# Sparse-attention layer on eight cores: head products in column tiles, query projections of three batches in row tiles, one of them issued before the masks

**Profiler page.** One profiled execution on the slowest core, in us unless ns is written; L12 is line 12 of the kernel. 1 busy time (PEld: TensorE's weight loads), 2 busy tenths in 40 slices (PEclk: granted clock), 3 DMA queues, 4 the chain that ended last, 5 costly groups with the idle time before them and its releaser, 6 DMA issues.

```text
span 192.0 us, 4193 instructions; the slowest of 8 cores (190.8 to 192.0 us)
## 1 busy us (share of the span) xinstructions
PE 179.2 (93%) x1499; PEld 143.2 (75%) x1499; DVE 153.0 (80%) x372; ACT 128.2 (67%) x281; POOL 49.3 (26%) x54
## 2 busy tenths in 40 slices
PE   6867789999999999989899899999999999999993
PEld 6744449998889999964232789898898887789662
DVE  2589947219999999999999638978899899989753
ACT  2145824128887277879989889799986876578610
POOL 8000000000000091299897345543700000000000
PEclk9999999999999999999999999999999999999999
DMA  6999956998995029969433040000000000000001
GB/s 137 292 290 387 374 193 255 372 327 197 336 331 213 0 73 329 288 229 286 196 126 120 29 126 0 3 2 0 3 2 3 0 3 0 2 3 2 3 0 55
DMA packets 7668, 26.83 MB, mean 140 GB/s; under 512 B 1248, under 2 KB 2528, under 8 KB 6496
## 3 DMA queue, kind: packets, MB, share of 16 engines
q1 hardware_dynamic: 7648, 26.56, 42.5%
HBM read 26.17 MB, written 0.39 MB: 138 GB/s over the span
## 4 chain that ended last, share of the span: by engine, by line
PE 76%; ACT 10%; DVE 7%; DMA 4%; issue 2%; SPq 0%; ACTq 0%
PE ps L962 66%; PE ps L1209 9%; DMA xreg<-in_x 4%; ACT Qh L496 2%; DVE small L731 2%; ACT treg L496 1%; ACT ireg L620 1%; ACT treg L615 1%; PE ps L1229 1%; ACT xreg L510 1%; PE ps L987 1%; DVE Sm L905 1%; ACT Wc L496 1%; DVE xreg L750 0%; DVE pairw L946 0%
## 5 line engine op out<-in xcount | busy, mean ns | idle before, releaser
L496 ACT ACTIVATE treg<-ps 128x384 f16<-128x384 f32 (+4 forms) x56 | 26.8, 501 | 9.8 <-PE ps L1209 6.3
L905 DVE CUSTOM_DVE_ANT_0 Sm<-ps,xreg 128x128 f32<-128x128 f32 (+7 forms) x32 | 24.0, 752 | 6.3 <-PE ps L962 4.5
L661 ACT ACTIVATE treg<-Sm,nmax 128x128 f32<-128x128 f32 (+7 forms) x32 | 24.7, 772 | 4.0 <-PE ps L1209 3.4
L928 DVE TENSOR_TENSOR treg<-ps,treg 128x384 f16<-128x384 f32 (+3 forms) x48 | 25.8, 546 | 1.3 <-ACT treg L496 1.2
L1209 PE MATMUL ps<-ident,treg 128*128 128x128 f32 x144 | 22.5, 277 | 0.2 <-ACT treg L661 0.2
L962 PEld LDWEIGHTS ps<-Vhl,treg 128*128 128x128 f16 x432 | 17.3, 98 | 5.5 <-issue 4.4
L962 PE MATMUL ps<-Vhl,treg 128*128 128x64 f16 x432 | 19.7, 193 | 0.5 <-DVE On L913 0.5
L873 DVE MAX8 top<-acc 128x8 f32<-128x1024 f32 x16 | 19.6, 1226 | 0.5
L875 DVE MATCH_REPLACE8 acc<-top,acc 128x1024 f32<-128x1024 f32 x16 | 19.3, 1208 | 0.0
L962 PE MATMUL ps<-KTh,Qh 128*128 128x512 f32 (+3 forms) x48 | 19.1, 398 | 0.0
L962 PE MATMUL ps<-KTl,Qh 128*128 128x512 f32 (+3 forms) x48 | 17.7, 368 | 0.0
(11 more groups left out here) (178 smaller groups left out, 366.2 us busy)
## 6 DMA issues: line engine op xcount, KB each, us to landing
ireg<-in_iqw SPq DMA_DIRECT2D x4, 1024.0 KB, 15.0
hreg<-in_headw SPq DMA_DIRECT2D x4, 1024.0 KB, 9.7
ireg<-in_vow SPq DMA_DIRECT2D x5, 576.0 KB, 10.9
spare<-in_vow SPq DMA_DIRECT2D x5, 576.0 KB, 12.1
xreg<-in_x SPq DMA_DIRECT2D x4, 512.0 KB, 9.4
pairw<-in_pairw SPq DMA_DIRECT2D x4, 512.0 KB, 11.4
hreg<-in_vow SPq DMA_DIRECT2D x3, 576.0 KB, 7.9
xreg<-in_WbT SPq DMA_DIRECT2D x1, 1024.0 KB, 14.3
```

Of the source, the lines that this page charges most:

```text
L496: return nc.scalar.activation(out, in_, ACT.Copy)
L661: nc.scalar.activation(Pr[i % 2][:, 0:n], Sm2[i % 2][:, 0:n], ACT.Exp, bias=nmax[:, i:i + 1], scale=-1.0, accum_out=den[:, i:i + 1]).then_ ...
L905: V.tensor_tensor_reduce(Sm2[i % 2][:, 0:n], src, mrep[:, mask_at(b):mask_at(b) + n], -SCALE, 3.0e38, ALU.add, ALU.min, nmax[:, i:i + 1]). ...
L928: V.tensor_tensor(PTl[:, n % NBUF, 0:nb * P], ps[:, BANK["turn", n], 0:nb * P], PTh[:, n % NBUF, 0:nb * P], ALU.subtract).then_inc(s_lo, 1)
```

**Old kernel.**

| what | value |
|---|---|
| time, median of 3 runs | 193.75 us |
| profiled execution's own time | 193.81 us |
| its span, slowest core (all: 190.8 to 192.0) | 192.0 us |
| TensorE busy | 179.2 us, 93% |
| VectorE busy | 153.0 us, 80% |
| ScalarE busy | 128.2 us, 67% |
| GpSimd busy | 49.3 us, 26% |
| TensorE share of the chain that ended last | 76% |
| granted TensorE clock, mean of the eight cores | 0.998 to 1.000 |

**Reference program.**

```python
xn = layernorm(x)
q_lat = rmsnorm(xn @ q_a_w, q_a_norm_w)                      # rank 192
q = (q_lat @ q_b_w)  -> 32 heads x (128 nope + 64 rope)
ckv = xn @ kv_a_w; kv_lat, k_pe = ckv[..., :64], ckv[..., 64:]
kv = rmsnorm(kv_lat, kv_a_norm_w) @ kv_b_w -> k_nope, v per head
q_pe, k_pe = rope(q_pe), rope(k_pe)
scores = (q_nope . k_nope + q_pe . k_pe) * 192 ** -0.5
idx_scores = sum over 16 heads of iw * relu(iq . ik), causal  # the indexer
mask = top 128 of idx_scores per row, and causal
out = softmax(where(mask, scores, -inf)) @ v @ o_w
ffn = xn @ W_base.T + b_base + top-2 LoRA experts
return x + out * silu(ffn)
```

**Modification.** It does five things. The first 128 rows of each head product become two column tiles of 64. The projections of batches 0, 1 and 2 are made by `both_queries`, in which the 64-row second half of the rope projection sits in rows 64 to 127 and that of the latent projection in rows 0 to 63, issued in turn. Batch 2 is projected before the masks, and `rope.2` and `latent.2` leave `PE_ORDER`. The key norms are made one top-k round earlier, with the square root ahead of the copies of batch 1. The order of products, copies, the first half of the ffn and the PSUM banks is rearranged.

```diff
@@ PE_ORDER, ACT_ORDER
-    rope.2 mask.0 mask.1 mask.2 score.0 mask.3 score.1 mask.4 turn.0 mask.5 score.2 latent.2 turn.1 turn.2 score.3
+    mask.0 mask.1 mask.2 score.0 mask.3 score.1 mask.4 turn.0 mask.5 score.2 turn.1 turn.2 score.3
...
-    mask.0 mask.1 mask.2 exp.0 mask.3 mask.4 turn.0 exp.1 latent.2 exp.2 mask.5 turn.1 high.2 turn.2 turn.3 exp.3
+    latent.2 mask.0 mask.1 mask.2 exp.0 mask.3 mask.4 turn.0 exp.1 exp.2 mask.5 turn.1 high.2 turn.2 turn.3 exp.3
...
-        CB, PB = (6, 6, 7, 7), (7, 1, 7, 7)
-        VOB = [7] + [(7, 0, 1)[p % 3] for p in range(NPAIR - 1)]
+        CB, PB = (6, 6, 3, 7), (7, 1, 7, 7)
+        VOB = [7] + [(2, 0, 1)[p % 3] for p in range(NPAIR - 1)]
...
-            copy(qT[0:Q2, 1, :], ps[0:Q2, 0, P:2 * P]).then_inc(s_qtc, 1)
+            for k in range(2):
+                copy(qT[k * Q2:(k + 1) * Q2, 1, :], ps[0:Q2, 0, P:2 * P]).then_inc(s_qtc, 1)
@@ scalar
             products(0)
-            products(1)
             act.wait_ge(s_kms, 1)
             nc.scalar.activation(small[:, 224:232], small[:, 216:224], ACT.Sqrt).then_inc(s_krt, 1)
+            products(1)
...
-            rope_queries(0)
             act.wait_ge(s_wkcol, 64)
             vo_products(0, VOB[0])
+            rope_queries(0)
             whole_and_high_keys(0)
             whole_and_high_keys(1)
-            latent_queries(1)
-            high_latent_queries(1)
             whole_and_high_keys(2)
             act.wait_ge(s_ffn, 1)
             copy(zbuf, ps[:, FFNB, :]).then_inc(s_zc, 1)
+            vo_products(1, VOB[1])
             whole_and_high_keys(3)
-            for p in range(1, ROPE_AFTER):
+            latent_queries(1)
+            high_latent_queries(1)
+            for p in range(2, ROPE_AFTER):
@@ vector: the mean squares after round 2 (was 3), the reciprocal after round 3 (was 4)
-                if k == 3:
+                if k == 2:
...
-                if k == 4:
+                if k == 3:
@@ tensor
                 for h in range(BH):
-                    mm(ps[:, WCB[b % 2][0], h * KVR:(h + 1) * KVR], w[:, h, 0:P], w[:, h, QR:QR + KVR])
+                    for a in range(2):
+                        half = slice(a * KVR, (a + 1) * KVR)
+                        mm(ps[half, WCB[b % 2][0], h * KVR:(h + 1) * KVR], w[:, h, half], w[:, h, QR:QR + KVR])
...
+            def both_queries(b):
+
+                w, wc = pairw[:, b % 2], Wc[:, b % 2]
+                pe.wait_ge(s_pairw[b % 2], 16 * (b // 2 + 1))
+                pe.wait_ge(s_wcc, 3 * (b + 1))
+                if b == 1:
+                    pe.wait_ge(s_ckvc, 2)
+                    pe.wait_ge(s_cf, 1)
+                elif b == 2:
+                    pe.wait_ge(s_voc, 1)
+                    pe.wait_ge(s_ktf, 2)
+                for p in range(BP):
+                    cols = slice(p * P, (p + 1) * P)
+                    mm(ps[:, PB[b], cols], w[:, 0, cols], qT[:, 0, :], p == 0, False)
+                    mm(ps[:, CB[b], cols], wc[:, 0, cols], qT[:, 0, :], p == 0, False)
+                for p in range(BP):
+                    cols = slice(p * P, (p + 1) * P)
+                    rope = mm(ps[:, PB[b], cols], w[Q2:P, 1, cols], qT[Q2:P, 1, :], False, p == BP - 1)
+                    latent = mm(ps[:, CB[b], cols], wc[0:Q2, 1, cols], qT[0:Q2, 1, :], False, p == BP - 1)
+                rope.then_inc(s_pe, 1)
+                latent.then_inc(s_c, 1)
+
             products(0)
             products(1)
-            pe.wait_ge(s_zero, 2)
-            rope_queries(0)
-            latent_queries(0)
-            rope_queries(1)
-            latent_queries(1)
+            pe.wait_ge(s_zero, 1)
+            both_queries(0)
             products(2)
+            both_queries(1)
             products(3)
             early_vo_products(0, 1)
 
+            def ffn(lo, hi):
+                for c in range(lo, hi):
+                    mm(ps[:, FFNB, :], xoT[:, c, :], WbT[:, c, :], c == 0, False)
+
+            pe.wait_ge(s_wb, 48)
+            pe.wait_ge(s_ckvc, 1)
+            ffn(0, 2)
             pe.wait_ge(s_krope, 1)
...
-            pe.wait_ge(s_wb, 48)
-            pe.wait_ge(s_ckvc, 1)
-            for c in range(HC):
-                mm(ps[:, FFNB, :], xoT[:, c, :], WbT[:, c, :], c == 0, False)
+            ffn(2, HC)
             mm(ps[:, FFNB, :], hwT[:, :], loraB, False, True).then_inc(s_ffn, 1)
             early_vo_products(1, EARLY_PAIRS)
+            both_queries(2)
...
                     if i == 0:
+                        pe.wait_ge(s_voc, 14)
...
+                    else:
+                        pe.wait_ge(s_cf, 3)
@@ host: the second half of the rope columns in rows 64 to 127
-    pairw[:, :, 0], pairw[:, :Q2, 1] = qpe[:, :P], qpe[:, P:]
+    pairw[:, :, 0], pairw[:, Q2:, 1] = qpe[:, :P], qpe[:, P:]
```

More of the change, by code:

```diff
@@ L415, in _ @@
             link(G.memset(acc[0:HALF, 512:S], FUTURE))
-            G.memset(qT[Q2:P, 1, :], 0.0).then_inc(s_zero, 1)
+            G.memset(Wc[Q2:P, :, 1, :], 0.0).then_inc(s_zero, 1)
             pool.wait_ge(s_zero, 1)
-            G.memset(Wc[Q2:P, :, 1, :], 0.0).then_inc(s_zero, 1)
-            pool.wait_ge(s_zero, 2)
             def low_queries(b, part, full, s_high, s_low):
@@ L1049, in _ @@
             pe.wait_ge(s_kvw, 16)
-            pe.wait_ge(s_qtc, 3)
+            pe.wait_ge(s_qtc, 4)
             pe.wait_ge(s_iql, 4)
@@ L1083, in rope_queries @@
                 pe.wait_ge(s_pairw[b % 2], 16 * (b // 2 + 1))
[L1084 to L1089, removed]
+                pe.wait_ge(s_rot, 6)
                 project(PB[b], pairw[:, b % 2]).then_inc(s_pe, 1)
@@ L1093, in latent_queries @@
                 pe.wait_ge(s_wcc, 3 * (b + 1))
[L1094 to L1097, removed]
+                pe.wait_ge(s_rot, 8)
                 project(CB[b], Wc[:, b % 2]).then_inc(s_c, 1)
@@ L1113, in early_vo_products @@
                         pe.wait_ge(s_zc, 1)
+                    elif VOB[p] == KTB[0]:
+                        pe.wait_ge(s_ktf, 1)
                     else:
```

**Forecast.** VectorE's top-k rounds were to bound the kernel up to the masks, TensorE behind them almost to the end. A mask stage some 0.9 us sooner made 0.9 to 1.1 us in sum: 192.8 us, 8 in 10 between 191.7 and 194.2.

**Outcome.** The kernel now needs 0.64% more time.

The changed kernel took 195.06 us (median of 13 executions, 194.18 to 196.59), against 193.75 us for the kernel before (13 executions): ratio 1.0064, 95% interval 1.004 to 1.0088. It is slower by 1.3 us, where 192.8 us had been forecast.

What follows compares the result with a forecast made beforehand.

Steps and rivals of the forecast that it cites:

- side case: Masks to third score: idle TensorE's clock falls to 1.2 GHz, 3 us of work takes twice as long, 195.5 us; slower 0.15.
- the sum: Whole kernel: mask stage about 0.9 us sooner, later work as before; 0.9 to 1.1 us gained, about 192.8 us.
- two idle stretches: Around the masks: TensorE idle for about 3 us and 2 us, longer than any in the earlier trace.
- The price of a fall: From the masks to the third score: 3 us of work takes twice as long at 1.2 GHz.
- What TensorE saves: Ahead of the masks: head products 2.4 us less, projections 1.0 us a batch, and a 0.88 us wait gone.
- The row tiles: Projections of three batches: 1.0 us saved in each if the two row tiles overlap fully.
- The gain at the masks: Mask stage: begins some 0.9 us sooner, as VectorE's masks end at 107.5 us and the first mask matmul began at 108.15.
- `latent.2` and the work behind: Behind the third score: removing its 1.9 us is hardly worth anything, its place becomes idle; work from there as before.

**Why the prediction was wrong.**

**The clock was a side case and was the main cause.** The changed kernel is 1.3 us slower mainly because TensorE's granted clock falls to half behind an idle stretch that the change opened. The step of the prediction that failed is the price of those stretches: the sum put it at nothing. The prediction said that TensorE would get two idle stretches of about 3 and 2 us around the masks, named a fall of the clock as the strongest way to a slower kernel, and gave "slower" 15%. The stretches came (0 to 1.7 us for the mask, and on every core 1.94 us for the second exponential), and in the profiled execution the granted clock behind them fell to 0.50, which is 1.2 GHz, on four of eight cores. Each of these took 1.6 us more from there to the end, 80.2 us instead of 78.6. With the 1.94 us filled by 16 transposes of the identity, whose result nothing uses, none of eight cores fell there, although the wait for the mask was left (1.67 us on two cores); the kernel took 194.8 us, with early falls of which more below. With only the wait for the mask filled three of eight fell, one of them with no wait at the mask at all, and the kernel took 196.2 us. Counting every profiled kernel made from the changed one: where the stretch held work, idle transposes or a real projection, none of 32 cores fell behind it; where it was empty, 7 of 16 did. Whether the wait for the mask adds to the chance is open: in the changed kernel three of the four cores with 1.45 us or more of it fell, and one of the four with less. What I failed to weigh is that the time is that of the slowest of eight cores: a fall that comes on half of them is nearly certain to be in the time. In the 13 executions of the changed kernel 64 of 104 cores had a mean clock below 0.994, three to seven of them each time, and in 7 executions of the kernel before, on another chip, 2 of 56. Where in the kernel these falls lay is known for the profiled execution alone.

The Trainium skill says of this, in "TensorE: Matmul & The Clock Gate", Part 1, that "the default state is throttled, and activity releases the throttle". As to the falls the traces agree: windows that lie wholly in one stand at 0.50, and each of 28 falls to 0.50 read in seven profiled executions began within 1.5 us behind a wait of 1.89 us or more. They don't show the start that way: the row has 1.00 from the first microsecond of the span on, although there, on core 1 of the changed kernel, 20 records of TensorE took 4.53 us and, from 7.22 us on, 17 of the same kind 2.02 us.

**The price of a fall was too high.** 3 us had been put down, the work up to the third score at half speed. The fall came later and took 1.6 us. That the side case's 195.5 us lies near the measured 195.06 is luck: its price was nearly double, and 192.8 + 3 would be 195.8.

**What TensorE saves, and when it is ready.** The head products were to fall by 2.4 us; they fell by 3.9 (5.05 + 5.06 = 10.1 us for the four batches, now 3.02 + 1.62 + 1.62 = 6.3). The row tiles were to save 1.0 us a batch and saved about 0.6: 3.7 us for both projections, now 3.1. That TensorE would stand ready 3 to 5 us sooner, at 103 to 105 us, was too much: it was done 1.7 us before the first mask matmul on core 1, 0.6 us on core 0 and not at all before it on core 5. Waits for weights (0.6 to 1.8 us), for ScalarE's copies (1.0) and for a PSUM bank held by the rotation (0.8 to 2.3) took the rest. None of this reached the end, as was forecast: VectorE's rounds set the start of the masks, and on the kernel before with the column tiles alone some 4 us of TensorE's work gave 0.57 us (there TensorE still waited 0.88 us for a copy of ScalarE's ahead of the masks).

**The gain at the masks.** 0.9 us was forecast, 0.5 measured (46.83 to 46.32 us behind VectorE's accumulations). The forecast set the end of VectorE's mask instruction, 107.5 us, against the first mask matmul at 108.15, which is 0.7 and not 0.9. And it is not that instruction that TensorE waits for, but a small copy issued just before it (L889). That copy took 0.47 us instead of 0.18 and began 0.1 us later behind the accumulations (45.71 instead of 45.62 us); the two make up the 0.4 us that were missing to 0.9.

**`latent.2` and the work behind.** That its place would become idle time was right (1.94 us, before 0.16), and so was that the work behind it takes as long as before: 78.6 us on the cores without a fall. What wasn't seen is that this projection, worthless for the time, kept TensorE busy and the clock up: with it put back no core fell behind that place, though the wait for the mask had grown to 2.8 us and two cores fell behind that instead (194.95 us).

The account: on cores without a fall the changed kernel reaches the second exponential's transposes 0.5 us sooner behind VectorE's accumulations (51.6 us on core 0, before 52.1) and needs the same 78.6 us from there. The median span of such cores is 191.15 us over 40 cores; the kernel before had 191.3 over the eight of its profiled execution, and 191.8 over 137 on another chip. Cores with a mean clock of 0.986 to 0.994, which is one fall, had 192.4 us as the median, and in 12 of the 13 executions the slowest of eight is among these or had two (192.6 to 194.8 us). The one exception is the fastest execution, 194.18 us, whose slowest core stood at 0.999 with 192.4 us.

Not all of the 1.3 us is the fall behind the masks. Four of the 13 executions had a core near 0.98, with two falls; the other nine have a median of 194.63 us, 0.9 above the kernel before. In the profiled one the other fall came between 13 and 17 us, behind a wait of 2.27 us for VectorE's normalised rows of x:

```profile
12.18 1.09 PE L987 MATMUL ps<-ident,xreg 128*128 128x128 f32 x8 [2.27 <-DVE xreg L750]
```

This part the change hardly touches (GpSimd has one memset fewer, ScalarE one copy more), and the kernel before with the column tiles alone had a fall at 18 to 22 us too. But the slowest core had a fall before 20 us in each of the profiled executions of the changed kernel and of the five made from it, and none of the eight had one in the profiled execution of the kernel before. With the stretch filled by transposes, two executions with such an early fall took 194.5 and 194.8 us, and one without any fall 193.5. How much of the 1.3 us the early falls make is open.

**What to carry to other kernels.**

Work that is off the critical path may still be what keeps TensorE's clock up: before moving a matmul out of a wait, read how long the hole will be (here 1.94 us was enough for a fall on 7 of 16 cores), and put other work or idle transposes there. With a metric of the slowest of eight cores, count a hazard that strikes each core now and then as one that strikes always. Reading each core's time from a fixed event to the end of its span gives the price of one event to 0.1 us, when the timings of the whole kernel can't.

**What the runs showed of the hardware.**

- The clock falls now and then, not by the length of one wait alone. The same 1.94 us was followed by a fall on four cores and not on four others; 2.76 and 2.75 us ahead of the masks by a fall, 2.69 and 2.54 us not.
- A fall behind idle time that is itself hidden costs nothing. Core 5 of the changed kernel stood at half rate from 91 to 93 us, behind a wait of 2.02 us for a PSUM bank, and was with 190.8 us one of the two shortest: the masks began 46.3 us behind VectorE's accumulations, as on the others.
- Float32 products with 64 columns of the stationary operand, set in turn into the two halves of the output's partitions, took much less than half of one with 128 columns: 96 of them 6.3 us, 0.065 us each, against 0.244 us for one of full width. In the kernel before, behind full ones, the same form had taken 0.084 us.
- VectorE's 16x128 copy took 0.18 us with GpSimd idle and, on seven cores of the changed kernel, 0.47 to 0.62 us while GpSimd ran its addition on `ebuf` (a part of `wearly`). Core 1 had them together from 105.59 us on, and its addition took 1.71 us; on core 5 the copy was over before the addition began. The Trainium skill, in "SBUF — State Buffer", section "Who interferes with whom", has a port pair that VectorE and GpSimd share, for which a VectorE copy in a 2-port mode contends, and which whoever issues first holds to the end of its instruction. The rows agree that the two slow each other. They don't show the holding to the end: on core 0 the copy ended at 107.12 us, while the addition ran from 106.42 to 107.98 (spans on GpSimd are rough). No run separates this from other causes:

```profile
104.30 1.71 POOL L485 TENSOR_SCALAR wearly<-wearly 128x512 f32<-128x512 f32 x1 [2.86 <-ACT wearly L654]
106.17 0.18 DVE L889 COPY maskb<-cmask 16x128 bf16<-16x128 bf16 x1
106.58 1.50 POOL L485 TENSOR_SCALAR wearly<-wearly 128x512 f32<-128x512 f32 x1 [3.48 <-ACT wearly L654]
```

The first row is core 1's, the others are core 5's.
